# Softmax sums of a grouped attention made by ones products on TensorE, with copies and later additions moved

**Profiler page.** One profiled execution on the slowest core, in us unless ns is written; L12 is line 12 of the kernel. 1 busy time (PEld: TensorE's weight loads), 2 busy tenths in 40 slices (PEclk: granted clock), 3 DMA queues, 4 the chain that ended last, 5 costly groups with the idle time before them and its releaser, 6 DMA issues.

```text
span 323.7 us, 5417 instructions; the slowest of 8 cores (321.3 to 323.7 us)
## 1 busy us (share of the span) xinstructions
PE 303.5 (94%) x1830; PEld 263.9 (82%) x1830; DVE 245.1 (76%) x528; ACT 214.0 (66%) x497; POOL 132.5 (41%) x145
## 2 busy tenths in 40 slices
PE   2996999999999999999999999999999999899981
PEld 2983898899899889879988998998898789776751
DVE  1679778868586857887778685868768699789955
ACT  3474677767458757537667574577677599389951
POOL 0229947465086044125433660861246830180000
PEclk9999999999999999999999999999999999999997
DMA  7998684473533562432544634334627487430001
GB/s 194 273 266 207 232 265 144 152 254 130 158 132 131 179 241 81 180 130 84 207 145 143 246 140 165 131 131 149 259 67 285 150 231 193 75 113 0 2 2 29
DMA packets 13019, 50.95 MB, mean 157 GB/s; under 512 B 1688, under 2 KB 2152, under 8 KB 8656
## 3 DMA queue, kind: packets, MB, share of 16 engines
q1 hardware_dynamic: 12608, 50.46, 48.9%
q10 hardware_dynamic: 128, 0.11, 0.1%
q0 software_dynamic: 256, 0.03, 0.1%
HBM read 50.33 MB, written 0.23 MB: 156 GB/s over the span
## 4 chain that ended last, share of the span: by engine, by line
PE 79%; DVE 11%; ACT 4%; DMA 3%; issue 3%; SPq 0%; POOL 0%; DVEq 0%; ACTq 0%
PE bank L857 44%; PE bank L892 10%; PE bank L896 5%; PE bank L954 4%; PE bank L1087 4%; PE bank L936 3%; DMA p_all<-in_first 3%; DVE p_all L1735 2%; ACT p_all L789 2%; PE bank L956 2%; DVE w_split L1362 1%; PE bank L1120 1%; PE bank L916 1%; DVE w_raw L1742 1%; DVE hb_s L1362 1%
## 5 line engine op out<-in xcount | busy, mean ns | idle before, releaser
L419 POOL TENSOR_TENSOR w_split<-w_raw,w_split 128x512 fp32r<-128x512 f32 x68 | 89.3, 1341 | 36.3 <-ACT w_split L503 19.6
L503 ACT ACTIVATE w_split<-w_raw 128x512 fp32r<-128x512 f32 x164 | 91.2, 625 | 3.5 <-DMA w_raw<-in_w 3.3
L857 PE MATMUL bank<-ctx_s,w_split 128*128 128x376 f32 x384 | 73.9, 338 | 0.0
L857 PE MATMUL bank<-w_split,ctx_s 128*128 128x512 f32 (+1 forms) x288 | 71.0, 396 | 0.0
L1362 DVE TENSOR_TENSOR w_split<-w_raw,w_split 128x512 fp32r<-128x512 f32 x96 | 69.2, 761 | 0.4 <-ACT w_split L503 0.3
L857 PEld LDWEIGHTS bank<-ctx_s,w_split 128*128 128x128 f32 x384 | 65.3, 188 | 0.7
L857 PEld LDWEIGHTS bank<-w_split,ctx_s 128*128 128x128 f32 (+1 forms) x288 | 52.7, 186 | 11.5
L410 POOL DMA_DIRECT2D v_s<-vbias_s x8 | 4.6, 569 | 72.7 <-DVE v_s L1362 72.7
L892 PE MATMUL bank<-w_split,hb_s 128*112 128x512 f32 x96 | 27.9, 405 | 1.8 <-POOL w_split L419 1.7
L524 ACT ACTIVATE p_all<-bank,nmax 112x376 f32<-112x376 f32 x32 | 18.1, 570 | 16.9 <-DVE nmax L1383 16.9
L531 ACT ACTIVATE pT_s<-bank 128x336 fp32r<-128x336 f32 x32 | 14.4, 449 | 20.0 <-PE bank L936 19.9
(11 more groups left out here) (142 smaller groups left out, 513.2 us busy)
## 6 DMA issues: line engine op xcount, KB each, us to landing
w_raw<-in_w SPq DMA_DIRECT2D x33, 1024.0 KB, 6.1
w_raw<-in_w SPq DMA_DIRECT2D x36, 256.0 KB, 5.9
q_row<-in_qrow SPq DMA_DIRECT2D x9, 224.0 KB, 7.1
bo<-in_rows SPq DMA_DIRECT2D x1, 896.0 KB, 19.9
p_all<-in_first SPq DMA_DIRECT2D x2, 443.5 KB, 4.9
p_all<-in_first SPq DMA_DIRECT2D x1, 887.0 KB, 9.2
bo<-in_gb SPq DMA_DIRECT2D x1, 448.0 KB, 9.1
p_all<-in_pick SPq DMA_DIRECT2D x1, 264.0 KB, 6.2
```

The source lines that it names most:

```text
L419: pool.tensor_tensor(lo, full, f32(hi), ALU.subtract).then_inc(w_lo_pool, 1)
L503: act.activation(hi, full, ACT.Copy).then_inc(w_hi, 1)
L857: mm = pe.matmul(out, l(a), r(b), start=(i == 0 and k == 0), stop=(i == len(pairs) - 1 and k == len(PASSES) - 1))
```

**Starting point.**

| | before |
|---|---|
| time, median of 3 runs | 325.54 us (324.51 to 326.29) |
| profiled execution: its own time | 325.53 us |
| span of its slowest core | 323.7 us (cores 321.3 to 323.7) |
| mean granted TensorE clock of that core | 0.994 |
| busy: PE, DVE, ACT, POOL | 94%, 76%, 66%, 41% |
| score, exponential and head stage of the last layer, on PE | about 288 to 314 us |

**Reference program.**

```python
def _gqa_forward(hidden_state, encoder_hidden_state, encoder_attention_mask, Wq, bq, Wk, bk, Wv, bv, Wo, bo, gamma, beta):
    q = hidden_state @ Wq + bq             # 512 -> 512, 32 heads of 16
    k = encoder_hidden_state @ Wk + bk     # 512 -> 128, 8 heads of 16
    v = encoder_hidden_state @ Wv + bv
    # query heads in 8 groups of 4 share a key and value head
    scores = jnp.einsum('bkgld,bksd->bkgls', q, k) * 16 ** -0.5 + mask
    attn = softmax(scores, axis=-1)
    out = jnp.einsum('bkgls,bksd->bkgld', attn, v)
    x = out.transpose(...).reshape(b, l, 512) @ Wo + bo + hidden_state
    mu, var = x.mean(-1), x.var(-1)
    return (x - mu) * rsqrt(var + 1e-6) * gamma + beta
```

**Change tried.** ACT's exponentials lose their row accumulator. Instead, `heads1_out` multiplies a tile of ones, held in the same wide form as the values, by the transposed exponentials, so that the sums come out of PE in the layout of the head outputs, each repeated over the 16 rows of its head. The spreading on POOL, the two groups of transposes of the sums and ACT's copies of them go. DVE inverts the sums from PSUM, 128x224 at a time instead of 112x16. Of the 24 copies of transposed tiles ACT now has 12 (10 before) and DVE 12 (14 before). The third call of `heads1_out` is moved from behind the last unit into and behind the last but one. The last query product takes the high part of its input first and its quarters in another order. Bias row and residual x come into the PSUM banks of the output product by an identity product (`residual_in`), so DVE's three additions to x go, and the statistics and the first step of the norm read PSUM, in two halves.

```diff
@@ -90,7 +90,8 @@
 QH_ACT = [(c, jp) for c, jp in PICKED if c % 2 == 0]
 QH_DVE = [(c, jp) for c, jp in PICKED if c % 2]
-PT_ACT = [(u, t) for u in range(len(UNITS)) for t in range(NT) if t == 0 or t == 2 and u % 4 == 3]
+PT_ACT = [(u, t) for u in range(len(UNITS)) for t in range(NT)
+          if t == 0 and u != LAST - 1 or t == 2 and (u % 2 == 1 or u == LAST - 1)]
 PT_DVE = [(u, t) for u in range(len(UNITS)) for t in range(NT) if (u, t) not in PT_ACT]
@@ -202,6 +203,7 @@
         pick = sb("pick", [P, PICK], F32R)
         wv_s = sb("wv_s", [P, 2, C * P], F32R)
         v_wide = sb("v_wide", [P, NT, KV, 2 * HS])
+        one_wide = sb("one_wide", [P, 2, 2 * HS])
         mask_sb = sb("mask_sb", [S, T])
         stats = sb("stats", [S, 6])
         stats_halves = sb("stats_halves", [S, 2, 6])
...
@@ -234,13 +235,11 @@
         pT1 = [raw_flat[:, RAW_FREE + i * J * S:RAW_FREE + (i + 1) * J * S] for i in range(PT_EARLY - NT - 2)] + [
             ctx_raw[:, i * J * S:(i + 1) * J * S] for i in range(NT)]
         z_sb = hT
-        rz_wide = q_sb[:, :].rearrange("s (j k d) -> s j k d", j=J, k=KV)
         k0_ps = (s_ps[0], s_ps[1], o_ps, y_ps)
         pv_ps = (o_ps, y_ps)
         f2_ps = (y_ps, s_ps[0])
         q1_ps = (t_ps, y_ps)
         q1_out = (proj[NUMBER["Q1", 0, 0] % 3], proj[(NUMBER["Q1", 0, 0] + 1) % 3])
-        z1_ps = (t_ps, s_ps[0])
         y1_ps = (y_ps, s_ps[1])
         v1_ps = (s_ps[1][:, 0:P], o_ps[:, 0:P], o_ps[:, P:2 * P])
         s1_ps = (s_ps[0], s_ps[1], y_ps)
...
@@ -447,6 +446,9 @@
                     pool.wait_ge(pick_out, 1)
                     pool.memset(p_sb[:, PR:PS * J, T:PW], 0.0).then_inc(pads, 1)
                     pool.memset(v_wide[:, :, :, :], 0.0).then_inc(pads, 1)
+                    for a in range(2):
+                        pool.memset(one_wide[:, a, a * HS:(a + 1) * HS], 1.0).then_inc(ones_set, 1)
+                        pool.memset(one_wide[:, a, (1 - a) * HS:(2 - a) * HS], 0.0).then_inc(ones_set, 1)
                 if w < GROUPS - 1:
                     key_columns(w + 1)
                 if w == GROUPS - 1:
@@ -468,9 +470,6 @@
                 other = slice((1 - a) * 4 * HS, (2 - a) * 4 * HS)
                 pool.wait_ge(pads, 5 + a)
                 pool.memset(f32(kh_all[other, :, a, 1:T1]), 0.0).then_inc(pads, 1)
-            pool.wait_ge(pads, 7)
-            add_bias_row(3)
-
             b = BLOCK["LO", 0]
             pool.wait_ge(fc2_mm, 2)
             for c in range(4):
@@ -481,10 +480,7 @@
                 hi, lo, full = weight_parts(("LO", 0), c)
                 pool.wait_ge(last_hi, c + 1)
                 pool.tensor_tensor(lo, full, f32(hi), ALU.subtract).then_inc(w_lo_pool, 1)
-            for jp in range(2):
-                js = slice(2 * jp, 2 * jp + 2)
-                pool.wait_ge(z1_inv, jp + 1)
-                pool.tensor_copy(rz_wide[:, js, :, :], zsum1[:, js, :].unsqueeze(3).broadcast_to([S, 2, KV, HS])).then_inc(z_wide, 1)
+            add_bias_row(3)
         @block.scalar
@@ -786,19 +782,14 @@
                 for n in items:
                     c, a, j, i = unit_item(u, n)
                     act.wait_ge(max1_done, J * u + n + 1)
-                    act.activation(p_sb[:, i, 0:T], p_sb[:, i, 0:T], ACT.Exp, bias=nmax1[:, i:i + 1], scale=-1.0,
-                                   accum_out=zsum1[:, j, 2 * c + a:2 * c + a + 1]).then_inc(exp1, 1)
+                    act.activation(p_sb[:, i, 0:T], p_sb[:, i, 0:T], ACT.Exp, bias=nmax1[:, i:i + 1], scale=-1.0
+                                   ).then_inc(exp1, 1)
             def probs1_out(u, t):
                 if (u, t) in PT_ACT:
                     act.wait_ge(t1_mm, NT * u + t + 1)
                     after(act, pv1_mm, pt_free(u, t))
                     act.activation(pT1[(NT * u + t) % PT_TILES], proj[t][:, 0:J * S], ACT.Copy).then_inc(pt1_act, 1)
-
-            def sums1_out(jp):
-                act.wait_ge(z_mm, jp + 1)
-                act.activation(z_sb[:, 2 * jp:2 * jp + 2, :], z1_ps[jp][:, 0:2 * S].rearrange("p (j q) -> p j q", j=2), ACT.Copy
-                               ).then_inc(z_out, 1)
             def heads1_hi(part):
@@ -823,8 +814,6 @@
                 probs1_out(u, 0)
                 if u + 2 <= LAST:
                     exps1(u + 2, range(0, 1))
-                if u == 4:
-                    sums1_out(0)
                 if u == 5:
                     heads1_hi(0)
                 if u + 2 <= LAST:
...
@@ -1178,19 +1166,21 @@
                     mm = pe.transpose(q1_ps[half][:, c % 2 * S:(c % 2 + 1) * S], x_sb[:, c * P:(c + 1) * P], ident[0:S, 0:S])
                 mm.then_inc(ht_mm, 1)
-            def queries1(half, part=range(C)):
+            def queries1(half, part):
                 cols = slice(half * D // 2, (half + 1) * D // 2)
+                if half == 0 and part[0] == 0:
+                    pe.wait_ge(proj_out, NUMBER["Q1", 0, 0])
+                pe.wait_ge(hb_hi, 2 * (LAYERS + 1) + part[0] // 2 + 1)
                 for c in part:
-                    if half == 0:
-                        if c == 0:
-                            pe.wait_ge(proj_out, NUMBER["Q1", 0, 0])
-                        if c % 2 == 0:
-                            pe.wait_ge(hb_lo, 2 * (LAYERS + 1) + c // 2 + 1)
-                        wait_low(pe, ("LQ", 0), c)
-                    for k, (a, b) in enumerate(PASSES):
-                        mm = pe.matmul(q1_out[half][0:S, 0:D // 2], hb_s[:, a, c, :], weights(("LQ", 0), b)[:, c, cols],
-                                       start=(c + k == 0), stop=(c == C - 1 and k == 2))
+                    wait_low(pe, ("LQ", 0), c)
+                    for b in range(2):
+                        pe.matmul(q1_out[half][0:S, 0:D // 2], hb_s[:, 0, c, :], weights(("LQ", 0), b)[:, c, cols],
+                                  start=(c + b == 0), stop=False)
+                pe.wait_ge(hb_lo, 2 * (LAYERS + 1) + part[0] // 2 + 1)
+                for c in part:
+                    mm = pe.matmul(q1_out[half][0:S, 0:D // 2], hb_s[:, 1, c, :], weights(("LQ", 0), 0)[:, c, cols],
+                                   start=False, stop=(c == C - 1))
                 if C - 1 in part:
                     mm.then_inc(proj_mm, 1)
@@ -1254,17 +1244,26 @@
                                       ident[0:S, 0:S])
                 mm.then_inc(t1_mm, 1)
-            def heads1_out(jp, a):
+            def heads1_out(jp, a, part=range(NT)):
                 if jp + a == 0:
                     pe.wait_ge(v1_out, NT)
+                    pe.wait_ge(ones_set, 4)
+                    picked(*PICKED[-1])
                 if jp == 1 and a == 0:
                     pe.wait_ge(o_norm, 1)
                 first = 2 * (2 * jp + a)
-                for t in range(NT):
+                for t in part:
                     wait_probs(pe, first, t)
                     wait_probs(pe, first + 1, t)
                     rows = P if t < NT - 1 else T - (NT - 1) * P
+                    for c in range(PAIRS):
+                        n = NT * (first + c // 2) + t
+                        sums = pe.matmul(t_ps[2 * HS * c:2 * HS * (c + 1), 2 * jp * S:2 * (jp + 1) * S], one_wide[0:rows, a, :],
+                                         pT1[n % PT_TILES][0:rows, c % 2 * 2 * S:(c % 2 + 1) * 2 * S],
+                                         start=(a + t == 0), stop=(a == 1 and t == NT - 1))
+                    if a == 1 and t == NT - 1:
+                        sums.then_inc(z_mm, 1)
                     for c in range(PAIRS):
                         n = NT * (first + c // 2) + t
                         mm = pe.matmul(o_ps[2 * HS * c:2 * HS * (c + 1), 2 * jp * S:2 * (jp + 1) * S], v_wide[0:rows, t, 2 * c + a, :],
@@ -1272,16 +1271,14 @@
                                        start=(a + t == 0), stop=(a == 1 and t == NT - 1))
                     mm.then_inc(pv1_mm, 1)
-            def sums1_turn(jp):
-                pe.wait_ge(z_wide, jp + 1)
-                if jp == 0:
-
-                    picked(*PICKED[-1])
-                else:
-                    pe.wait_ge(max1_done, J * len(UNITS))
-                for j in range(2 * jp, 2 * jp + 2):
-                    mm = pe.transpose(z1_ps[jp][:, j % 2 * S:(j % 2 + 1) * S], q_sb[:, j * P:(j + 1) * P], ident[0:S, 0:S])
-                mm.then_inc(z_mm, 1)
+            def residual_in():
+
+                pe.wait_ge(y_add, GROUPS + 2)
+                pe.wait_ge(bo_add, 4)
+                pe.wait_ge(max1_done, J * len(UNITS))
+                for half in range(2):
+                    pe.matmul(y1_ps[half][0:S, 0:D // 2], ident[0:S, 0:S], x_sb[:, half * D // 2:(half + 1) * D // 2],
+                              start=True, stop=False)
             def out1_first():
@@ -1290,11 +1287,13 @@
                         if h + l + r == 0:
                             pe.wait_ge(o_hi, 2 * GROUPS + 1)
                             pe.wait_ge(o_lo, 2 * GROUPS + 1)
+                            pe.wait_ge(last_hi, C)
```

(75 more changed lines are left out.)

**Estimate beforehand.** From the first head product on, PE alone was taken to set the time: +1.9 us there, +0.8 for the inversions, -0.8 for DVE's additions, in sum +1.9 us, so 327.4 us, range 325.0 to 329.2.

**Outcome.** Slower: a run takes 1.2% more time than it did.

| | before | after |
|---|---|---|
| time | 325.78 us (median of 4, 324.51 to 326.29) | 329.33 us (median of 4, 329.0 to 330.2) |
| ratio | | 1.012, 95% interval 1.0092 to 1.0148 |
| span of the slowest core | 323.7 us | 327.2 us |
| PE instructions in the trace | 1830 | 1932 |

A forecast was written before the change was run, and what follows sets the result against it.

The forecast's parts named there:

- The direction: Whole kernel: slower by 0.6%; chances 0.52 for slower, 0.36 for within half a per cent, 0.12 for faster.
- the chief mechanism: Head product on PE: the ones products double all four calls, 4 x 1.27 = 5.1 us of added work.
- PE's work behind the first head product: Last layer, first head product to the heads' end: PE alone needs some 19.2 us, ending at 316.0 at best, +1.9 us.
- The step ahead of it: Loop start to first head product: one DVE copy less brings that product forward by 0.5 us, to 296.8.
- The inversions: DVE's 128x224 inversions, once in the loop, once in the tail: estimated 1.4 us each, together +0.8 us.
- The tail: End of the kernel: DVE's additions of 0.43 and 0.33 us leave the chain, -0.8 us.
- the reordered queries: Last query product in its new order: off the chain, given 0.

**Why the prediction was wrong.**

It forecast 327.4 us, 1.9 us slower, with up to 329.2 us; the kernel took 329.33 us against 325.78. The direction and the chief mechanism were right: the sums come from more work on PE, whose queue has little room for it. The size was not, and one step had the wrong sign.

**The cause, with its number.** Each call of the head product carries 12 more products of ones and takes 2.41 us and not 1.27, which is 4.6 us over four calls. With both inversions made cheap (plain copies in their place), leaving the ones products out took the time from 328.09 to 324.71 us, 3.4 us less. These products are the main cause of the loss; the change as a whole, with its gains, costs 3.55 us. With the old way of the sums put back and all else kept the kernel took 325.44 us, against 325.24 for the kernel before on that chip: the loss is gone.

**The step that failed: PE's work behind the first head product, and what the gaps can take of it.** The prediction added up this work from single prices, 19.2 us, and let PE do it without a gap. That is 2.5 us more than the 16.7 us that the stretch took before, for 5.2 us of added work, so more than half of the work would vanish in gaps. The trace has 21.3 us from the first head product (296.34) to the output product (317.61), 2.1 us above the sum, and the miss has two halves. PE is busy for 20.2 us of it, 1.0 us more than the sum: above all a unit with its four score products takes 2.2 us, and the prediction had 1.85, though its own prices, 1.34 us for the twelve transposes and 0.17 us for each score product, make 2.0 (a score product takes 0.25 us from start to start). And 1.1 us stay idle: 0.58 us for one of ACT's copies of transposed tiles, and behind the inversion 0.32 us for DVE's masks and 0.19 us for a copy by DVE. The trace of the kernel before would have told: PE was busy for 14.96 of the 16.69 us, so 1.73 us was all that added work could hide in, and 14.96 and 5.2 make the 20.2 us. The output product starts 4.26 us later than before, counted from the last operation ahead of the changed part, where the prediction had 1.9 us and a share of the 0.8 us for the inversions.

**The step ahead of it, missed in sign.** The prediction brought the first head product forward by 0.5 us against the loop, since DVE has a copy less before it. It came 0.46 us later, 8.28 us behind the loop's first transposes in place of 7.82. DVE did save the time: its next copy starts 0.53 us sooner in the loop (7.28 us behind the first transposes, 7.81 before). But the copy went to ACT, where it stands behind exponentials that wait for masks, and PE waited 0.58 us for it. With only the split of the copies put back to 10 on ACT and 14 on DVE the first head product came 0.44 us sooner; the time of the kernel, 1.0115 times that before against 1.012, doesn't show the difference. The copy is a link of PE's chain, and its new place is later.

**The inversions: right cause, half the size.** The prediction worked out some 6 ns an element from 112x16 at 0.24 us and 112x1 at 0.15 us, and so 1.4 us for 128x224. It measured 1.56 us. It gave +0.8 us to both together; with plain copies in their place the changed part is 1.6 us shorter by the trace, and the ratio of the times goes from 1.012 to 1.0092, some 0.9 us, with intervals that overlap. 0.96 us of the 1.6 lie in the loop, where the prediction saw only one late copy: DVE first stands idle for 0.97 us until the sums are there, and then masks and copies wait for the inversion, so that the next scores of PE wait too. In the tail the first step of the output product covers all but some 0.7 us. The Trainium skill says in "VectorE: DVE Perf Modes", section "First, the fixed hardware budget", that a reciprocal runs as iterated divide steps with a repeat count of 8. The trace agrees in kind: the inversion took 1.56 us, and a plain copy of the same 128x224 took 0.39 us.

**The tail: right.** DVE's additions off the chain were to give 0.8 us. From the last step of the output product to the joined statistics it is 2.33 us and was 3.14 us.

**The rest ahead of the loop: a gain from an edit that was not priced.** The prediction gave the reordered queries nothing, and that was nearly right: alone they took 325.94 us against 325.24 us, a ratio of 1.0017 with 1 inside its interval. It missed the bias row, which POOL now adds later. Before, it ran beside a subtraction of DVE whose two inputs both lie in SBUF, and held it for 1.07 us. Moved alone on the kernel before, it made that 0.31% faster (0.18% to 0.44%), about 1 us. The Trainium skill, "SBUF — State Buffer", section "Who interferes with whom", says that such a DVE instruction contends with a GpSimd instruction that reads SBUF; the trace agrees, 1.75 us in place of 0.68. In the changed kernel 0.75 us of this are left; that the new query order costs the other 0.3 us once the conflict is gone is inferred, not run.

**The sum, by the traces.** Up to the joined statistics the changed part is 4.06 us longer. The new way of the sums is +4.64, the difference to the kernel with only the old way put back: ones products +3.68, inversions in their new form +1.63, and -0.67 for the old path that is gone. All else is -0.58: -0.75 ahead of the loop, -0.88 from the output product on, and +1.05 between them. Of these 1.05 us, 0.71 lie ahead of the first head product, where PE waits for ACT's copies in that kernel. The other 0.34 us belong to the residual's identity products, the moved third call and the new split of the copies together; the first two were not run alone, so their shares are open.

**What to carry to other kernels.**

Before you move work to an engine that "has gaps", take its busy and idle time in that very stretch: the idle time is the most that can hide added work (here 1.73 us for 5.2 us), and the busy time plus the added work is a better floor than a sum of single prices. Then ask of each gap what ends it: a gap that ends with another engine's instruction can stay, as 1.1 us did here. A reduction that an instruction gives nearly free as an accumulator (an exponential 375 wide starts every 0.59 us with it and every 0.50 us without) is not worth 12 small products a call on the engine that sets the pace, nor the wider inverse that its layout asks for. When a large edit holds a small one like the place of a single POOL addition, time it alone: here it gave about 1 us by itself.

**What the runs showed of the hardware.**

- DVE's reciprocal of 128x224 from PSUM took 1.56 us, and of 112x16 in SBUF 0.24 us: between these two the time grows by about 6 ns an element. A plain copy of the same 128x224 took 0.39 us, so a sum is better inverted while it is narrow and widened after that.
- A DVE subtraction with both inputs in SBUF (128x512, 0.68 us) took 1.75 us beside a POOL addition of 1.28 us. DVE's masks, with one input in PSUM and one in SBUF, were not slowed beside POOL's splits of Wo: 0.54 us each in that stretch of the changed kernel, as without.
- Four products of 32 rows (fp32, 224 columns) are eight instructions and go by in 0.38 us on PE at full clock, ones or values alike, though each instruction lasts 0.36 us: products that stand side by side share the time, but a second set for another bank takes as long again.
